# Output sums of four tiles on TensorE, a split last load, and an earlier expert choice in a graph-attention and expert kernel

## The diff under test

Three things. The sums of tiles 4 to 7 move from VectorE to TensorE: it multiplies the identity with `x1`, with the first results and with the second, all into one PSUM bank, and ScalarE copies that out; 29 idle products run ahead of them. The last tile's results are loaded in two pieces, of 64 and 10 rows. And choice, ranks, placement and scatter of each tile come one step sooner, with the logits put ahead of the ranks on TensorE and the choice behind the softmax pass on VectorE.

```diff
+        SUMS = [(0, 4), (8, NT - 1), (NT - 1, NT), (4, 8)]
+        ON_PE = 3
+        RESULTS = [(0, 4), (4, 8), (8, NT - 1)]
+        FROM = [0, 2, 3, 1]
+        LAST_ROWS = [(0, LAST // 16 * 16), (LAST // 16 * 16, LAST)]
...
-        PLACE_AT = {v1 + 2: b for b, (v0, v1) in enumerate(BATCHES)}
-        SCATTER_AT = {5: ((0, 0), (0, 1), (1, 0)), 6: ((1, 1),), 7: ((2, 0), (2, 1), (3, 0)), 8: ((3, 1), (4, 0), (4, 1)),
-                      9: ((5, 0), (5, 1)), 10: ((6, 0), (6, 1), (7, 0), (7, 1)), 11: ((8, 0), (8, 1)), 12: ((9, 0), (9, 1)),
-                      13: ((10, 0), (10, 1))}
+        PLACE_AT = {v1 + 1: b for b, (v0, v1) in enumerate(BATCHES)}
+        SCATTER_AT = {4: ((0, 0), (0, 1), (1, 0)), 5: ((1, 1),), 6: ((2, 0), (2, 1), (3, 0)), 7: ((3, 1), (4, 0), (4, 1)),
+                      8: ((5, 0), (5, 1)), 9: ((6, 0), (6, 1)), 10: ((7, 0), (7, 1), (8, 0)), 11: ((8, 1), (9, 0), (9, 1)),
+                      12: ((10, 0), (10, 1))}
...
@@ sync (scalar likewise, for the second results, and then the copy)
+                for g, (t0, t1) in enumerate(RESULTS):
+                    sp.dma_start(y2[:, 0, t0:t1, :], results[:, t0:t1, :]).then_inc(y2_in[g], 16)
+                for p0, p1 in LAST_ROWS:
+                    sp.dma_start(y2[p0:p1, 0, NT - 1, :], results[p0:p1, NT - 1, :]).then_inc(y2_in[len(RESULTS)], 16)
...
+                t0, t1 = SUMS[ON_PE]
+                act.wait_ge(sum_ps, 1)
+                act.copy(x1[:, t0:t1, :], sum_bank[:, :].rearrange("p (t d) -> p t d", d=D)).then_inc(sums_done[ON_PE], 1)
@@ tensor, step
                     weigh(0)
+                    if has(t - 2):
+                        logits_of_tile()
                     if t in PLACE_AT:
                         ranks_ahead(PLACE_AT[t])
                     weigh(1)
                     if t in PLACE_AT:
                         ranks(PLACE_AT[t])
-                    if has(t - 2):
-                        logits_ahead()
-                        logits_of_tile()
                     weigh(2)
-                elif t >= NT:
+                elif has(t - 2):
+                    row_transposed()
+                    logits_ahead()
+                    logits_of_tile()
                     ranks_ahead(PLACE_AT[t])
...
                     ranks(PLACE_AT[t])
@@ tensor, after the experts
+                t0, t1 = SUMS[ON_PE]
+                keep_clock(x_bank[1], 29)
+                pe.wait_ge(mv2_ready, NT)
+                pe.matmul(sum_bank[:, :], identf[:, :], x1[:, t0:t1, :], start=True, stop=False)
+                pe.wait_ge(y2_in[FROM[ON_PE]], 32)
+                pe.matmul(sum_bank[:, :], identf[:, :], y2[:, 0, t0:t1, :], start=False, stop=False)
+                pe.matmul(sum_bank[:, :], identf[:, :], y2[:, 1, t0:t1, :], start=False, stop=True).then_inc(sum_ps, 1)
@@ vector, step
-                if has(t - 3) and t <= NT - 1:
-                    choose(t - 3)
                 if has(t + 1):
                     softmax_pass(t + 1, q)
                 if t == 1:
                     attended(0, q)
+                if has(t - 2):
+                    choose(t - 2)
                 if has(t + 2):
                     masked(t + 2, par)
...
-                if has(t - 2) and t >= NT - 1:
-                    choose(t - 2)
```

More of the change, by code:

```diff
@@ L94, in gat_moe @@
         y_bank, h_bank, x_bank, back_bank = banks[0:2], (banks[2], banks[6]), banks[4:6], (banks[7], banks[3])
+        sum_bank = banks[4]
         padded = nc.dram_tensor("padded_rows", [MT * P + NP, ROW], F32, kind="Internal").ap()
@@ L262, in gat_moe @@
         g_add = sem("g_add")
-        SUMS = [(0, 4), (4, 8), (8, NT - 1), (NT - 1, NT)]
-        y2_in = [sem(f"y2_in{i}") for i in range(len(SUMS))]
+        SUMS = [(0, 4), (8, NT - 1), (NT - 1, NT), (4, 8)]
[3 more added lines that the diff above has]
+        LAST_ROWS = [(0, LAST // 16 * 16), (LAST // 16 * 16, LAST)]
+        y2_in = [sem(f"y2_in{i}") for i in range(len(RESULTS) + 1)]
+        sum_ps = sem("sum_ps")
         sums_done = [sem(f"sums_done{i}") for i in range(len(SUMS))]
@@ L410, in _ @@
                     sp.wait_ge(y_out[i], 16 * MT // OUTS)
[L411 to L414, removed]
+                results = y_dram[0:NP, :].rearrange("(p t) d -> p t d", p=P)
+                for g, (t0, t1) in enumerate(RESULTS):
+                    sp.dma_start(y2[:, 0, t0:t1, :], results[:, t0:t1, :]).then_inc(y2_in[g], 16)
+                for p0, p1 in LAST_ROWS:
+                    sp.dma_start(y2[p0:p1, 0, NT - 1, :], results[p0:p1, NT - 1, :]).then_inc(y2_in[len(RESULTS)], 16)
             for g, (t0, t1) in enumerate(SUMS):
@@ L620, in _ @@
                     act.wait_ge(y_out[i], 16 * MT // OUTS)
[L621 to L624, removed]
+                results = y_dram[NP:2 * NP, :].rearrange("(p t) d -> p t d", p=P)
+                for g, (t0, t1) in enumerate(RESULTS):
+                    act.dma_start(y2[:, 1, t0:t1, :], results[:, t0:t1, :]).then_inc(y2_in[g], 16)
+                for p0, p1 in LAST_ROWS:
+                    act.dma_start(y2[p0:p1, 1, NT - 1, :], results[p0:p1, NT - 1, :]).then_inc(y2_in[len(RESULTS)], 16)
+                t0, t1 = SUMS[ON_PE]
+                act.wait_ge(sum_ps, 1)
+                act.copy(x1[:, t0:t1, :], sum_bank[:, :].rearrange("p (t d) -> p t d", d=D)).then_inc(sums_done[ON_PE], 1)
         @block.tensor
@@ L755, in step @@
                         ranks(PLACE_AT[t])
-                    if has(t - 2):
-                        logits_ahead()
-                        logits_of_tile()
                     weigh(2)
-                elif t >= NT:
+                elif has(t - 2):
+                    row_transposed()
+                    logits_ahead()
+                    logits_of_tile()
                     ranks_ahead(PLACE_AT[t])
-                    if has(t - 2):
-                        row_transposed()
                     ranks(PLACE_AT[t])
-                    if has(t - 2):
-                        logits_ahead()
-                        logits_of_tile()
             attention_steps(step)
@@ L1096, in _ @@
                 for g, (t0, t1) in enumerate(SUMS):
-                    dve.wait_ge(y2_in[g], 32)
+                    if g == ON_PE:
+                        continue
+                    dve.wait_ge(y2_in[FROM[g]], 32 if FROM[g] < len(RESULTS) else 32 * len(LAST_ROWS))
                     m = rows_of(t0)
```

## The program it belongs to

```python
h = layernorm(x)
e = leaky_relu(h @ a[:D] + (h @ a[D:]).T, 0.2)
att = softmax(where(adj > 0, e, -9e15), axis=1)
x = x + att @ h
xf = layernorm(x)
top, idx = top_k(xf @ Wr + br, 2); gates = softmax(top)
for e in range(64):
    y = relu(xf @ W1[e] + b1[e]) @ W2[e] + b2[e]
    out += combine[:, e:e+1] * y      # the gate where e was picked, else 0
return x + out
```

## The kernel as it stood

| what | us |
|---|---|
| time, median of 3 runs | 180.96 (180.42 to 183.73) |
| profiled execution, its own time | 181.42 |
| its span in the trace | 179.70 |
| TensorE busy | 146.2 (81%) |
| VectorE busy | 131.2 (73%) |
| ScalarE busy | 81.4 (45%) |
| GpSimd busy | 80.8 (45%) |
| 22 row scatters on GpSimd | 28.2 busy, mean 1.28 each |

### Profiler output for the unedited kernel

The page is one execution under the profiler, slowest core; times in us unless marked ns, Lnnn a source line. Parts: engine busy times, 40 slices in busy tenths (PEclk is TensorE's granted clock), DMA queues, the critical chain, the costliest instruction groups (busy, mean ns, idle before and its releaser), DMA issues.

```text
span 179.7 us, 3861 instructions
## 1 busy us (share of the span) xinstructions
PE 146.2 (81%) x1254; PEld 128.0 (71%) x1255; DVE 131.2 (73%) x465; ACT 81.4 (45%) x174; POOL 80.8 (45%) x102
## 2 busy tenths in 40 slices
PE   6399599899989999997518999999989999996000
PEld 2164399788979888885404998989989999995000
DVE  4684998889999999856400998798768888885053
ACT  0226898999987887612001223333323333332000
POOL 2482004411188688768720046464535546456200
PEclk9958969999999999997556999999999999999755
DMA  4999998785545899401118999999998110101375
GB/s 110 281 386 413 334 289 258 263 271 199 170 145 160 230 339 339 145 30 49 46 28 219 305 309 302 288 276 279 287 298 264 33 44 29 48 30 44 57 286 149
DMA packets 38612, 36.08 MB, mean 201 GB/s; under 512 B 2872, under 2 KB 35424, under 8 KB 38590
## 3 DMA queue, kind: packets, MB, share of 16 engines
q1 hardware_dynamic: 32272, 29.40, 52.9%
q0 software_dynamic: 1984, 3.81, 6.2%
q10 hardware_dynamic: 4334, 2.59, 5.2%
HBM read 28.84 MB, written 6.94 MB: 199 GB/s over the span
## 4 chain that ended last, share of the span: by engine, by line
PE 47%; DVE 21%; DMA 12%; issue 9%; POOL 5%; ACT 3%; ACTq 1%; DVEq 1%; POOLq 0%; SPq 0%
PE bank L788 15%; PE bank L798 15%; PE bank L718 6%; DVE low L967 5%; DVE soft L943 5%; DMA pT<-expert_rows 4%; DMA x_sb<-in_x_dram 3%; POOL padded_rows L470 3%; PE bank L806 2%; DMA padded_rows<-rows 2%; PE bank L777 2%; DMA adj_sb<-padded_rows 2%; PE bank L710 2%; ACT soft L565 2%; PE bank L641 2%
## 5 line engine op out<-in xcount | busy, mean ns | idle before, releaser
L495 POOL DMA_INDIRECT expert_rows<-relu_s,dst_i x36 | 34.5, 958 | 41.5 <-ACT relu_s L595 40.0
L1030 DVE TENSOR_SCALAR hidden<-bank,b1T 128x96 f32<-128x96 f32 x128 | 34.6, 312 | 17.4 <-PE bank L788 15.3
L798 PE MATMUL bank<-hidden,w_ring 128*128 128x96 f32 x256 | 39.0, 275 | 0.2 <-DVE soft L1045 0.2
L788 PE MATMUL bank<-pT,w_ring 128*128 128x96 f32 x256 | 37.8, 271 | 0.6 <-ACT pT L587 0.3
L718 PE MATMUL bank<-hx,pT 128*128 128x129 f32 (+1 forms) x242 | 34.1, 287 | 1.8 <-ACT pT L555 1.5
L788 PEld LDWEIGHTS bank<-pT,w_ring 128*128 128x128 f32 x256 | 33.5, 191 | 1.2 <-issue 1.2
L798 PEld LDWEIGHTS bank<-hidden,w_ring 128*128 128x128 f32 x256 | 33.7, 192 | 0.4 <-issue 0.4
L718 PEld LDWEIGHTS bank<-hx,pT 128*128 128x128 f32 (+1 forms) x242 | 29.8, 192 | 3.7 <-ACT pT L555 3.2
L470 POOL DMA_INDIRECT padded_rows<-rows x22 | 28.2, 1280 | 6.9 <-issue 5.8
L595 ACT ACTIVATE relu_s<-bank,gate 128x128 f32<-128x128 f32 x36 | 13.2, 367 | 32.0 <-PE bank L806 30.7
L478 POOL TENSOR_TENSOR rstd<-ve,neg_half 128x1 f32<-128x1 f32 (+1 forms) x11 | 10.0, 913 | 31.6 <-DVE ve L957 31.5
(11 more groups left out here) (110 smaller groups left out, 175.2 us busy)
## 6 DMA issues: line engine op xcount, KB each, us to landing
w_ring<-in_L_ffn_W_dram SPq DMA_DIRECT2D x64, 256.0 KB, 4.6
adj_sb<-in_adj_dram SPq DMA_DIRECT2D x10, 677.0 KB, 4.4
padded_rows<-w_ring SPq DMA_DIRECT2D x1, 2394.0 KB, 16.2
adj_sb<-padded_rows ACTq DMA_DIRECT2D x1, 1396.5 KB, 10.8
adj_sb<-padded_rows SPq DMA_DIRECT2D x1, 598.5 KB, 7.3
expert_rows<-relu_s,dst_i POOLq DMA_INDIRECT x36, 2.9
x_sb<-in_x_dram SPq DMA_DIRECT2D x2, 256.0 KB, 4.4
pT<-expert_rows SPq DMA_DIRECT2D x2, 256.0 KB, 3.9
```

Source lines behind the costliest of these rows:

```text
L495: pool.indirect_dma_start(y_dram, bass.IndirectOffsetOnAxis(ap=dst_i[:, m:m + 1], axis=0), y_rows[:, m % OUTS, :], None).then_inc(y_out[m ...
L788: last = pe.matmul(h_bank[k][:, c * CAP:(c + 1) * CAP], w1_ring[:, s, c * P:(c + 1) * P], xT[:, at:at + CAP], start=True, stop=True)
L798: last = pe.matmul(y_bank[k][:, 0:CAP], w2_ring[:, s, c, :], hidden[:, e % 4, c, 0:CAP], start=(c == 0), stop=(c == HC - 1))
L1030: dve.tensor_scalar(hidden[:, e % 4, c, 0:CAP], h_bank[e % 2][:, c * CAP:(c + 1) * CAP], b1T[:, c, e:e + 1], 0.0, ALU.add, ALU.max).then_i ...
```

## Expected

The prediction took the last row scatters, which the experts wait for, and the tail after the experts to set the end. Gains of 2.4 + 0.7 = 3.1 us off 180.96 gave 177.9 us, range 176.3 to 179.9 us.

## Measured

Change in run time: +2.8%.

The kernel after takes 186.17 us (median of 4 runs, 184.67 to 190.16); the kernel before took 180.69 us beside it. The ratio is 1.028, with a 95% interval of 1.019 to 1.038: slower by about 2.8%, where 1.7% faster was predicted.

What follows compares the result with a forecast made beforehand.

Steps and rivals of the forecast that it cites:

- The wrong step: Steady steps of attention: VectorE does the same work in another order, counted as nothing, up to 0.3 us a step lost.
- The wait for logits: Steady steps, VectorE: the choice may have to wait for the logits, losing up to 0.3 us a step.
- The gain at the end of attention: GpSimd's last row scatters: last deviation at about 81.2 us, five scatters follow instead of six, 2.4 us gained.
- The gain in the tail: After the experts: split last load and sums taken off VectorE end that work near 176 us, gaining 0.7 us.
- One product of 512 columns: TensorE's sums in the tail: about 1.1 us each, from four products of 129 columns in 1.09 us.
- The landing of the second group: Tail, TensorE: results land near 173.5 us; two products and the copy follow, ending near 176.4 us.
- the last write: End of the tail: a larger block is written last, after the copy; no time was given for it.
- The rival with the slow clock: Tail, TensorE: 29 idle products last until 178.5 us, sums at half speed, near 186 us; slower by over 2%: chance 0.05.

## Afterwards

### Why the prediction was wrong

The main cause: the change put the softmax pass on VectorE directly behind the variance of the tile before, and GpSimd, which starts on that variance, fell behind. Beside the softmax pass its reciprocal deviation took 1.88 us, against 0.54 to 0.57 us beside the choice, and two of the three row scatters queued behind it took 2.47 and 2.18 us. So the fifth tile's deviation started 3.7 us after its input was there, and ScalarE, TensorE and VectorE waited for it in turn. From the first softmax pass to the last row scatter the kernel took 75.97 us, against 71.67 before. Swapping just the softmax pass and the choice in the kernel before, with nothing else changed, made it 185.59 us against 180.74, a ratio of 1.029; the whole change has 1.028. Putting small placement instructions between the variance and the softmax pass in the changed kernel, with the last tiles' placement where the change has it, brought it to 181.2 us, a ratio of 1.005, and that stretch to 71.43 us.

- **The wrong step: in the steady steps VectorE does the same work in another order, and nothing is counted for it.** VectorE's work was nearly the same (131.2 us busy before, 130.7 after), but the order decides what runs beside it on GpSimd. The pipeline from the first softmax pass to the last tile's division went from 61.84 to 67.35 us, while 0.3 us a step was allowed for at most, and for another reason. About 1.0 of these 5.5 us stands in the kernel with the placement between the two as well, which lost nothing, and is given back behind the division; most of it is one tile's placement, 0.7 us, that now comes ahead of it.
- **How 1.3 us per deviation became 5.5 us.** In most steps the stretch costs little: the softmax pass also ends earlier, and from the seventh to the tenth tile the steps of after are within 0.1 us of before's. The loss falls between the fifth and the seventh tile (5.2 of the 5.5 us). There the first three scatters stand in GpSimd's queue ahead of the next deviation, two of them stretched to over 2 us; it started 3.7 us after its input, ScalarE waited 3.35 us, and the exponential behind it came 4.3 us after its softmax pass had ended. VectorE then stood 3.18 us for logits. In the kernel before, a deviation behind the same three scatters started 1.0 us after its input; of the 2.7 us between, the stretched deviation ahead made 1.3 and the scatters 1.6, less 0.2 for shorter gaps and a slightly longer step. With the scatters put back to their old steps all deviations stayed as long, and the pipeline took 63.70 us: the queue was the larger part.
- **The wait for logits was named as the risk, but the loss does not need it.** With only the softmax pass moved ahead of the choice and all choices in their old steps, no choice waited for logits, and the time was lost all the same (185.59 us).
- **The gain at the end of attention was put too high.** 2.4 us were forecast from an earlier last deviation and one scatter less behind it (the forecast's own starts, 90.02 and 87.5 us, make 2.5). From the last tile's division to the last row scatter the gain is 9.83 - 8.62 = 1.2 us. The deviation came 1.8 us after the division instead of 2.3, where 1.3 us of gain was put: it stood behind a scatter that had waited 1.58 us for its slots. And the first of the last two scatters started after a gap of 0.71 us instead of 0.30, apparently for the last tile's slots, which VectorE had only just made.
- **The gain in the tail, 0.7 us, did not come.** The split load did its part: VectorE's sums ended 7.56 us after the start of the loads instead of 8.40. One product of 512 columns took 1.12 us, as estimated (1.1). The landing of the second group, put at 4.8 us behind the start of the loads, was mis-sized: TensorE could start 5.36 us behind it. Even so the copy ended at 7.96 us, 0.4 us sooner than the sums before. What took the gain back is a term put at nothing: the last write, 256 KB now, took 0.5 us longer than the 37 KB before. The tail alone in the kernel before gave a ratio of 1.006 (1.000 to 1.012). Whether that half per cent is the change's is open; the end of its trace is 0.2 us longer.
- **The rival with the slow clock did not happen.** It had the 29 idle products ahead of TensorE's sums, and these sums, at half rate, and put the time near 186 us. The idle products took 6.42 us and one sum product 1.12 us, at a granted clock of 1.00 (2.4 GHz). The time of 186 us was met by chance, from another cause. By the rival's own terms it would have been more: 178.5 us, three products of twice 1.1 us, a copy of 0.6, a last write of 2.6 and the 1.7 us between span and time make about 190 us.
- **What stays open.** The medians differ by 5.5 us, the stages behind the first softmax pass by 4.2. The traces differ in their start as well, from 16.75 to 19.65 us over seven kernels with the same code up to there; no run shows how much of the rest that is. Nor is it shown why one scatter took 2.47 us beside the mask's pass, and others 1.10.

The Trainium skill, "SBUF — State Buffer", section "SBUF: two separate sides", says that VectorE and GpSimd share one pair of ports, that an instruction of VectorE with two SBUF inputs, if it starts first, takes it for its whole length against GpSimd's that read SBUF, and that "the other fully blocks". The trace agrees: the softmax pass reads two SBUF tensors (this kernel keeps its tensors in SBUF and the results of TensorE in PSUM), and a deviation that started 0.1 us behind it, at 66.48 us, ended 0.4 us after it. The choice reads its logits from PSUM, and beside it the deviation took 0.54 to 0.57 us.

### What to carry to other kernels

When the order of instructions on VectorE is changed, look in the timeline at what GpSimd starts on the result just ahead of the moved instruction: a long pass over two SBUF tensors put there stretched it here from 0.54 to 1.88 us. A few small instructions between a result that GpSimd waits for and such a pass, with the scatters later by them, brought this kernel from 186.17 to 181.2 us. Then follow the in-order queues: the delay of a small instruction is paid by everything behind it on the engine that waits for it, here ScalarE's exponential, even if both work for different tiles.

### What the runs showed of the hardware

- GpSimd's indirect scatters of 128 rows are stretched too: 0.95 to 0.96 us alone, 2.18 and 2.24 us when they start 0.2 us behind the start of a softmax pass. Beside the mask's pass, of the same length, many took only 1.10 us, but the first of the changed kernel 2.47 us; a deviation beside the mask's pass took 1.81 us.
- In the kernel before it was mostly the scatters that were stretched (four of 2.1 to 2.3 us), off the path, and three of the eleven deviations (1.82 to 1.90 us). In the kernel after it was nine deviations (1.74 to 1.91 us) and two scatters (2.18 and 2.47 us). GpSimd's sum does not tell where the time is lost: scatters and deviations took 38.2 us before and 43.6 after.
- Back to back, scatters of 128 rows that took 0.96 us each were followed by 0.3 us in which GpSimd waits for nothing that the profile shows: about 1.26 us a scatter. The last tile's two, of 74 rows, took 1.34 to 1.36 us each.
